# Query, key and value projections merged into one stage, by Strassen's scheme

### Which function is being tuned?

```python
def proj(x, W, bias):
    y = x @ W.T + bias
    y = y.reshape(b, s, H, dk, M)
    return jnp.transpose(y, (0, 2, 1, 3, 4))
qh, kh, vh = proj(q, Wq, bq), proj(k, Wk, bk), proj(v, Wv, bv)

def interfere(x):
    return x + 0.1 * amp[0] * jnp.einsum('bhsdi,hij->bhsdj', x, interference)
qh, kh, vh = (interfere(qh), interfere(kh), interfere(vh))
...
x = x + jnp.tanh(g_xattn[0]) * _L0_xattn_ref(_layernorm(x), ctx_4096, ctx_4096, ...)
```

### What does the change do?

The two stages become one, `project`, which runs in twelve phases: four of 512 tokens for queries, four for keys, four for values. In a phase the product of 512 tokens by 1,024 by 1,024 is cut into a 2 by 2 by 2 arrangement (256 tokens, 512 inputs, 512 outputs), and seven block products replace the eight. Sums of input blocks are made on GpSimd (`combine`), sums of weight blocks on VectorE and GpSimd, and sums of the products by VectorE as it takes them out of PSUM (`take`). Operands are split after the sums. For queries and keys a matmul has 256 moving columns (tokens); for values it has 512 (outputs). Products of one sort share two PSUM banks, products of the other sort two more. Weights of the next projection are folded between the products of the one before. The loads of the first attention unit are issued in phases 9 and 10.

```diff
-def project_q(nc, e):
...
+QUADS = (("C11", 1), ("C21", 4), ("C22", 5), ("C12", 6))
+def project(nc, e):
...
+    PHASES, WEIGHTS = 12, 3
+    RING, HI_RING, COLS = 10, 3, 2 * P
+    ORDER = (0, 1, 2, 3, 4, 6, 5)
+    LEAD = {6: (7,), 0: (1, 2), 1: (3,), 2: (4,), 3: (5,), 4: (6,)}
+    keyed = lambda n: n < 8
+    weight = lambda n: n // 4
+    on_a = lambda i: i in (0, 1, 5, 6)
...
+            def combine(n, which):
+                o = {k: source(7 * n + k) for k in range(7)}
+                to, x, y, op = {"T3": (o[3], o[6], o[5], ALU.subtract), "T2": (o[2], o[3], o[0], ALU.add),
+                                "T1": (o[5], o[5], o[0], ALU.subtract), "T4": (o[4], o[1], o[2], ALU.subtract)}[which]
...
+                pool.tensor_tensor(to[:], x[:], y[:], op).then_inc(combined, 1)
...
+            def operand_lo(m):
+                n, i = divmod(m, 7)
+                dve.wait_ge(hi_done, m + 1)
...
+                dve.tensor_tensor(low(m)[:], source(m)[:], chi[m % HI_RING][:].bitcast(F32), ALU.subtract).then_inc(lo_done, 1)
...
+            def weight_lo(w, i):
...
+                dve.tensor_tensor(wlo[i][:], x[:], whi[i][:].bitcast(F32), ALU.subtract).then_inc(w_lo, 1)
...
+            def third_weight(w):
...
+                dve.tensor_tensor(wsrc[3][:], a11[:], other[:], ALU.subtract).then_inc(weights_d, 1)
...
+            def second_weight(w):
...
+                dve.tensor_tensor(wsrc[2][:], (wsrc[4] if w == 0 else a22)[:], wsrc[3][:], ALU.subtract).then_inc(weights_d, 1)
...
+            def take(n, i, h):
...
+                elif i == 2:
+                    dve.wait_ge(first_read, 2 * n + h + 1)
+                    a = dve.tensor_tensor(half_of(n, x, h), bank_in, half_of(n, x, h), ALU.add)
+                elif i == 3:
+                    dve.wait_ge(taken, taken_after(n, 2, h))
+                    if h == 0:
+                        until_free(dve, "X2", n, "C22", 1 if keyed(n) else 0)
+                    if keyed(n):
+                        for q in (2 * h, 2 * h + 1):
+                            a = dve.scalar_tensor_tensor(block_of("X2", q), bank_block(3, q), deltas[weight(n)][:, q:q + 1],
+                                                         block_of(x, q), ALU.add, ALU.add)
+                    else:
+                        a = dve.tensor_tensor(half_of(n, "X2", h), bank_in, half_of(n, x, h), ALU.add)
+                elif i == 4:
...
+            moments(0)
             normalise(0)
-            w.split_lo(dve, 0)
-            w.split_lo(dve, 1)
+            moments(1)
             normalise(1)
-            turned_lo(0)
-            w.split_lo(dve, 2)
-            w.split_lo(dve, 3)
-            turned_lo(1)
-            weights()
-            for n in range(STEPS):
-                if n in NORM_AT:
-                    normalise(NORM_AT[n])
-                    normalise(NORM_AT[n] + 1)
-                output(n)
-                if n in TURN_AT:
-                    turned_lo(TURN_AT[n])
-                    turned_lo(TURN_AT[n] + 1)
+            moments(2)
+            normalise(2)
+            weight_lo(0, 0)
+            moments(3)
+            normalise(3)
+            moments(4)
+            operand_lo(0)
+            weight_lo(0, 1)
+            dve.wait_ge(biased, 1)
+            dve.tensor_tensor(deltas[0], bqf[:, 4:8], bqf[:, 0:4], ALU.subtract)
+            dve.tensor_tensor(deltas[1], bkf[:, 4:8], bkf[:, 0:4], ALU.subtract)
+            dve.tensor_tensor(bvf[:, 512:], bvf[:, 512:], bvf[:, 0:512], ALU.subtract).then_inc(differences, 1)
+            third_weight(0)
+            second_weight(0)
+            dve.wait_ge(differences, 1)
+            for n in range(PHASES):
+                w, v = n // 4, n % 4
+                for i in range(7):
+                    if n or i:
+                        take(*divmod(7 * n + i - 1, 7), 1)
+                    if i == 5 and keyed(n):
+                        quadrant_lo(n)
+                    for k in LEAD.get(i, ()):
+                        if 7 * n + k < 7 * PHASES:
+                            operand_lo(7 * n + k)
+                    if v == 0 and i < 5:
+                        weight_lo(w, ORDER[2 + i])
+                    if v == 3 and w < 2:
+                        if i == 4:
+                            third_weight(w + 1)
+                            second_weight(w + 1)
+                        if i == 5:
+                            weight_lo(w + 1, 0)
+                        if i == 6:
+                            weight_lo(w + 1, 1)
+                    if n < 3:
+                        if i < 4:
+                            normalise(4 * n + 4 + i)
+                        if i < 3:
+                            moments(4 * n + 5 + i)
+                    if n < 2 and i == 6:
+                        moments(4 * n + 8)
+                    if n == PHASES - 1:
+                        if i in (3, 4):
+                            first_maximum(2 * i - 6)
+                            first_maximum(2 * i - 5)
+                        if 2 <= i < 6:
+                            output_weights_lo(2 * i - 4)
+                            output_weights_lo(2 * i - 3)
+                    take(n, i, 0)
+            take(PHASES - 1, 6, 1)
...
-            def product(n):
-                g, o, k = group(n), n % NC, tokens(n)
-                if o == 0:
-                    pe.wait_ge(xlo, 4 * g + k.stop)
-                if n < NC:
-                    w.ready(pe, 7 + o // 2 % 2)
-                if n >= 4:
-                    pe.wait_ge(qlo, n - 3)
-                three_passes(pe, bank(n),
-                             lambda x, c: (w.hi, w.lo)[x][:, c, o * P:(o + 1) * P],
-                             lambda y, c: xt[y][:, g % 2, c, k.start * P:k.stop * P], range(NC)).then_inc(mm, 1)
...
-            def keys(g, o):
-                n = NC * g + o
-                if n >= 4:
-                    pe.wait_ge(klo, n - 3)
-                three_passes(pe, by_tile(kb[:, o % 4, :]),
-                             lambda x, c: (wk.hi, wk.lo)[x][:, c, o * P:(o + 1) * P],
-                             lambda y, c: ct[y][:, base(g):base(g) + 4, c, :], range(NC)).then_inc(mm, 1)
...
-            def values(g, i, halves=(0, 1)):
-                j = base(g) + ORDER[g][i]
-                for h in halves:
-                    n = 2 * (4 * g + i) + h
-                    if g == 0 and i == 0:
-                        wv.ready(pe, 7 + h)
-                    if n >= 4:
-                        pe.wait_ge(vdone, n - 3)
-                    three_passes(pe, vb[:, n % 4, :],
-                                 lambda x, c: ct[x][:, j, c, :],
-                                 lambda y, c: (wv.hi, wv.lo)[y][:, c, h * 512:(h + 1) * 512],
-                                 range(NC)).then_inc(vmm, 1)
...
+            def product(n, i, h):
+                m = 7 * n + i
+                if h == 0:
+                    pe.wait_ge(lo_done, m + 1)
+                    if n % 4 == 0:
+                        pe.wait_ge(w_lo, 7 * weight(n) + max(ORDER.index(k) for k in range(i + 1)) + 1)
+                if i == 0 and n:
+                    pe.wait_ge(taken, taken_after(n - 1, 6, h))
+                elif i == 0:
+                    pe.wait_ge(biased, 1)
+                if i == 1:
+                    pe.wait_ge(first_read, 2 * n + h + 1)
+                if i == 2 and n:
+                    pe.wait_ge(taken, taken_after(n - 1, 4, h))
+                if i in (3, 4, 6):
+                    pe.wait_ge(taken, taken_after(n, i - 1, h))
+                if i == 5:
+                    pe.wait_ge(taken, taken_after(n, 1, h))
+                opens = i not in (1, 6)
+                if keyed(n):
+                    for q in (2 * h, 2 * h + 1):
+                        to = bank(i, h)[:, (q % 2) * COLS:(q % 2 + 1) * COLS]
+                        for c in range(4):
+                            for x, y in ((0, 0), (0, 1), (1, 0)):
+                                a = pe.matmul(to, (whi, wlo)[x][i][:, c, q * P:(q + 1) * P],
+                                              (chi[m % HI_RING], low(m))[y][:, c, :], start=opens and q % 2 == c == x == y == 0,
+                                              stop=c == 3 and x == 1, skip_group_check=True)
+                else:
+                    for c in range(4):
+                        for y, x in ((0, 0), (0, 1), (1, 0)):
+                            a = pe.matmul(bank(i, h), (chi[m % HI_RING], low(m))[y][:, c, h * P:(h + 1) * P],
+                                          (whi, wlo)[x][i][:, c, :], start=opens and c == x == y == 0,
+                                          stop=c == 3 and y == 1, skip_group_check=True)
+                a.then_inc(mm, 1)
...
+            for r in range(4):
+                fill(("w", 0, r))
+            fill(("x", 0))
+            fill(("x", 1))
+            pe.wait_ge(bvr_set, 1)
+            for c in range(NC):
+                pe.wait_ge(folded, c + 1)
```

(276 more changed lines are left out.)

838 lines of the change are left out of this document (360 added, 478 removed).

### What did one profiled run look like?

The page is one execution under the profiler, slowest core; times in us unless marked ns, Lnnn a source line. Parts: engine busy times, 40 slices in busy tenths (PEclk is TensorE's granted clock), DMA queues, the critical chain, the costliest instruction groups (busy, mean ns, idle before and its releaser), DMA issues. The chain is left out here.

```text
span 1997.1 us, 46676 instructions
## 1 busy us (share of the span) xinstructions
PE 1917.4 (96%) x18782; PEld 1499.0 (75%) x18782; DVE 1054.8 (53%) x1812; ACT 672.6 (34%) x1112; POOL 367.8 (18%) x341
## 2 busy tenths in 40 slices
PE   8999999999998999999999899999799999999998
PEld 8988888888876777777776477777467777777787
DVE  6542331121125555555554555554778888874546
ACT  3221320111013344444444211111466676674111
POOL 0000000000002111111110300001456666651000
PEclk9999999999997999999999999999899999999999
DMA  6423444426276455455452445554754444533443
GB/s 226 148 106 127 169 151 152 157 94 209 83 281 260 167 199 212 165 204 212 169 201 76 165 169 189 189 189 150 231 168 146 151 143 143 149 108 103 140 146 139
DMA packets 171678, 328.73 MB, mean 165 GB/s; under 512 B 58321, under 2 KB 92753, under 8 KB 163345
## 3 DMA queue, kind: packets, MB, share of 16 engines
q1 hardware_dynamic: 169440, 326.05, 46.2%
q10 hardware_dynamic: 2096, 0.61, 0.1%
HBM read 200.25 MB, written 125.83 MB: 163 GB/s over the span
## 5 line engine op out<-in xcount | busy, mean ns | idle before, releaser
L1461 ACT ACTIVATE a_pt<-a_st_bank 128x1024 f32<-128x1024 f32 x128 | 131.1, 1024 | 270.4 <-PE a_st_bank L1510 270.4
L1806 POOL TENSOR_TENSOR a_sm<-a_sm,a_nmax 113x1024 f32<-113x1024 f32 x84 | 159.6, 1907 | 78.8 <-DVE a_nmax L1857 78.8
L1403 DVE TENSOR_REDUCE a_nmax<-a_s_bank 128x8 f32<-128x1024 f32 x122 | 149.3, 1223 | 14.7 <-PE a_s_bank L1498 8.3
L1851 DVE TENSOR_TENSOR a_sm<-a_s_bank,a_band 113x1024 f32<-113x1024 f32 x84 | 102.7, 1222 | 21.1 <-PE a_s_bank L2102 18.5
L227 PE MATMUL q_qb<-q_xt_hi,wq_hi 128*128 128x512 f32 (+1 forms) x320 | 111.6, 349 | 0.8 <-DVE wq_lo L169 0.8
L2102 PE MATMUL a_s_bank<-a_ks,a_qs 64*49 64x256 f32 x1344 | 94.8, 397 | 17.9 <-DVE a_sm L1851 11.4
L227 PE MATMUL q_qb<-q_xt_hi,wq_lo 128*128 128x512 f32 (+1 forms) x320 | 111.0, 347 | 0.0
L227 PE MATMUL q_qb<-q_xt_lo,wq_hi 128*128 128x512 f32 (+1 forms) x320 | 110.9, 347 | 0.0
L1157 ACT ACTIVATE f_shared<-f_banks,p_b 128x1024 f32<-128x1024 f32 x32 | 35.7, 1114 | 217.0 <-PE f_banks L1217 217.0
L1201 PE MATMUL f_banks<-f_hi,f_xt_hi 128*128 128x512 f32 x256 | 105.3, 411 | 1.4 <-DVE f_lo L214 1.4
L1373 POOL TENSOR_TENSOR wo_xin<-wo_xin,wo_gbias 128x1024 f32<-128x1024 f32 x16 | 38.1, 2382 | 361.6 <-DMA wo_xin<-in_x 361.6
(11 more groups left out here) (234 smaller groups left out, 4366.2 us busy)
## 6 DMA issues: line engine op xcount, KB each, us to landing
k<-raw SPq DMA_DIRECT2D x64, 256.0 KB, 2.5
a_qs<-q SPq DMA_DIRECT2D x16, 1024.0 KB, 5.4
a_ks<-k SPq DMA_DIRECT2D x16, 1024.0 KB, 7.3
a_vraw<-v SPq DMA_DIRECT2D x32, 304.0 KB
q_xin<-in_x SPq DMA_DIRECT2D x16, 512.0 KB, 4.5
q<-q_out_lo SPq DMA_DIRECT2D x32, 256.0 KB, 2.7
q<-q_out_hi SPq DMA_DIRECT2D x32, 256.0 KB, 2.7
kv_cin<-in_ctxT SPq DMA_DIRECT2D x16, 512.0 KB, 4.8
```

The lines of the kernel that those rows point to most:

```text
L1403: dve.tensor_reduce(to, scores[:].rearrange("p b (h x) -> p b h x", h=4), X, ALU.max, negate=True).then_inc(maxed, 1)
L1461: act.activation(pt[:, s % 2], st_bank[:].rearrange("p b (h x) -> p (b h) x", h=4), ACT.Exp).then_inc(expd, 1)
L1806: pool.tensor_tensor(sm[live, k], sm[live, k], nmax[live, k, :].unsqueeze(2).to_broadcast([LIVE, 16, KEYS]), ALU.add).then_inc(shifted, 1)
L1851: dve.tensor_tensor(sm[live, k], scores, band[live].unsqueeze(1).to_broadcast([LIVE, 16, KEYS]), ALU.add).then_inc(added, 1)
```

### How long did it take before?

| what | value |
|---|---|
| median of three runs | 1997.08 us (1997.01 to 1999.03) |
| span of the profiled execution (its own time is not listed apart) | 1997.1 us |
| mean granted TensorE clock, as a share of full speed | 0.989 |
| TensorE busy | 1917.4 us, 96% of the span |
| VectorE busy | 1054.8 us, 53% |
| ScalarE busy | 672.6 us, 34% |
| GpSimd busy | 367.8 us, 18% |
| last value matmul of `project_kv` starts at | 608.7 us |

### What happened to the run time?

Run time went up by 1.3%.

The changed kernel takes 2025.68 us (median of four runs, 2019.36 to 2028.53) against 1998.05 us before on the same chip: a ratio of 1.0134, 95% interval 1.0118 to 1.0150. It is slower by about 27 us where 21 us less had been forecast. The first score matmul of the attention stage starts at 640.8 us instead of 610.7 us, and the last matmul of the program starts 30.2 us later; so the whole loss lies in the merged stage.

The account below looks back on a forecast made before the run. The prediction took TensorE to bound the projections. Its terms, -43 us for TensorE and +12, +4 and +6 us for VectorE, summed to -21 us, so 1976 us, with a range of 1953 to 1998 us.

Parts of the forecast that it names:

- ScalarE and GpSimd should have room: Merged projection stage: these two engines were expected to have time for their added work; no cost was counted.
- the pace of VectorE: Projections: splitting 1,024 columns takes 1.22 us, reading 512 from PSUM 0.69; a product costs VectorE about 2.6 us, TensorE 5.8.
- TensorE's gain: Projection matmuls: 515 us before, 472 us after, so 43 us saved, not the 64 us of an eighth.
- VectorE's own weight work: Projection phases: VectorE's losses, 12 us in phase 0, 4 us for weight sums, 6 us in phases 1, 2, 4, 8.
- 12 us in the first of the twelve phases (phase 0): Phase 0: each of five steps also has a 2,048-column weight split and normalisation, taking 8 to 9 us; about 12 lost.
- 4 us for the first weight sums: Start of the projections: the weight sums before the first two products may cost 4 us more.
- 6 us in phases 1, 2, 4 and 8: Those four projection phases together were expected to lose 6 us.
- The rival that was named: Query and key phases: late takes, one microsecond at each of 56 products, give 2032 us; any slower result had chance 0.12.

### Why was the prediction wrong?

**Main cause.** The forecast was 1976 us, 21 us faster; the kernel takes 2025.7 us, 27 us slower. The cause is the work that the change gives to GpSimd. With GpSimd's sums and splits cut to a few columns, so that their results are left out and all else is kept, the kernel takes 1969.5 us, 56 us less (54 us when each is set against the kernel before as measured beside it), and is 26 us faster than before. The two-input streams of GpSimd slow those of VectorE, and their results come late; TensorE waits for VectorE where a weight is made.

**The step that failed** is "ScalarE and GpSimd should have room", and with it the pace of VectorE. The split of an operand of 1,024 columns (VectorE makes its low part) was priced at 1.22 us from a stage in which GpSimd did nothing: in the windows before the change it has no instruction at all between 300 and 560 us. In the changed kernel the same split takes 1.22 us alone and 3.00 us in the mean beside a GpSimd stream, and a split of 2,048 columns takes 2.28 us alone and up to 6.7 us when a stream runs beside most of it. A busy share says whether an engine has time, not whether its neighbour keeps its pace. When GpSimd was held busy for about as long with operations of one column, all splits of 1,024 columns returned to 1.21 to 1.24 us and the kernel took 1993.2 us; so about 32 of the 56 us are pace, and about 24 us are the lateness of GpSimd's sums, which the prediction had not counted either.

The Trainium skill, page "SBUF — State Buffer", section "Who interferes with whom", says that a VectorE instruction with two SBUF inputs contends with a GpSimd instruction that reads SBUF, since its second input comes through a read interface that the two share, and that one with at most one SBUF input does not, unless it runs in one of VectorE's 2-port modes. This case's trace agrees with both halves: 3.00 us instead of 1.22 us for splits with both inputs in SBUF, and 682 ns beside GpSimd against 691 ns before for takes (readings of a product out of PSUM) with one input in PSUM.

**TensorE's gain held, its size did not.** The prediction counted 43 us, less than an eighth, because 256-column matmuls start every 120 ns and 512-column ones, as it read a window, every 222 ns. The second pace was misread: the window's 90 matmuls include some that began before it, and by their starts the distance is 227 ns, before and after the change. The same sum with 227 ns is 525 - 475 = 50 us. With GpSimd's streams and VectorE's weight work both cut, the kernel takes 1946.5 us, 49 us below the one before; this number also contains the start-up and the hand-over of the stage.

**VectorE's own weight work: the total came out, the places did not.** The prediction took 12 us in the first of the twelve phases (phase 0), 4 us for the first weight sums and 6 us in phases 1, 2, 4 and 8, 22 us in all. Cutting that work as well, with GpSimd already quiet, gave 1969.5 - 1946.5 = 23 us. But start-up and phase 0 became only 10 us shorter, phases 1 and 2 not at all, 4 and 8 together 5 us, and phases 3 and 7, in which the next weight is made and for which the prediction had nothing, 5 and 6 us. That the totals agree is partly luck. With GpSimd's work all but gone, the kernel is 26 us faster than before where the sum said 21; the term that was missing was larger than the whole gain.

**The rival that was named,** a take that is late in every query and key phase and gives 2032 us, comes near the time but is not what happens. Plain phases 1 and 2 run without a stall: phase 1 takes 43.8 us, as with GpSimd quiet. The loss sits in phases 0, 3, 7 and 8 for the most part (22, 7, 9 and 7 us of the 56); phases 4, 5 and 6 lose 5, 3 and 2 us.

**The clock fell with the stalls.** Before the change the granted clock in the stage is 1.00 in every window until 580 us. In the changed kernel it falls to 1.2 GHz again and again after idle stretches of TensorE, for 75 us in all up to the end of the stage; with GpSimd held busy by one-column operations it is 44 us, with GpSimd's operations cut 20 us, and with VectorE's weight work cut as well 3 us. How much of the 27 us is clock and how much is waiting was not separated, and the 32 and 24 us above contain both.

**Moving the sums is no way out by itself.** With the block sums and weight sums on VectorE, the kernel took 2018.5 us: the conflict goes for the most part, and an estimated 72 us of added VectorE work, worked out from the free pace (48 sums at 1.2 us and 6 at 2.3 us), takes its place. Whether another order of the same work would beat the kernel before was not tried.

### What carries over to other kernels?

Before work is given to an engine that looks idle, ask whom it shares a path with: VectorE's operations with both inputs in SBUF ran at less than half their pace beside GpSimd's two-input streams here, those with an input in PSUM kept it. A duration from a stage in which the other engine was quiet is the lower bound of what the same instruction takes afterwards. And an average over a stage hides such a loss: VectorE was busy less than two thirds of the stage, yet the loss arose in the few phases in which its chain is the longest. A pace is read from the starts of instructions: the count of a window also holds what began before it, and gave 222 ns here where the starts lie 227 ns apart.

### What did the hardware show that was not expected?

GpSimd pays as well: its sum of 1,024 columns has a median of 2.41 us and took 3.7 us each in the start-up, beside VectorE's sums and splits. The ends of the instructions there fit two engines that take turns, a whole instruction at a time. GpSimd's first sum ends at 37.47 us, and the 2,048-column sum that VectorE began at 35.12 us ends 2.14 us later; GpSimd's second sum ends 2.20 us after that, VectorE's next one 2.15 us after that, GpSimd's third 2.21 us, a 1,024-column split 1.09 us, GpSimd's fourth 2.24 us and the next split 1.08 us. Each step is a little under what the instruction takes alone (2.28, 2.41 and 1.22 us). That turns are the mechanism is a reading of these rows, not an experiment.

A 256-column matmul costs more than half of a 512-column one, 120 against 227 ns, while the 128-column transposes of the same stage start every 109 ns at full clock, by the starts in the trace; from 256 to 128 columns a matmul with its own weights hardly gets cheaper here.
